# The first two row tiles of a fused GNN and mixture-of-experts kernel in another order

## The diff under test

The scales of x are made per quarter instead of per half. ch is made by ACT straight from x (scale and bias), and x is normalized in place later, for cl only: quarters 0 and 1 by DVE, 2 and 3 by ACT. The four masks of tiles 0 and 1 are made by DVE with one comparison each. Tile 0 has its mask sums in a PSUM bank of its own and gets no u pass: high @ cl and mask @ cl are added last, in 64 matmuls behind tile 1's first three passes, so its scale is needed only for its sums. Tile 1's passes run without tile 0's u pass between them.

```diff
+        macc0 = PS[:, 7, :]
...
             def cur_high(g):
-                act.wait_ge(ln_ready[g], 1)
-                sl = slice(g * LNT, (g + 1) * LNT)
-                act.activation(ch[:, sl, 0:D], xall[:, sl, :], ACT.Copy).then_inc(ch_ready, 1)
+
+                act.wait_ge(stats_ready, g + 1)
+                for t in range(g * LNT, (g + 1) * LNT):
+                    ins = act.activation(ch[:, t, 0:D], xall[:, t, :], ACT.Identity, bias=shift[:, t:t + 1],
+                                         scale=rstd[:, t:t + 1])
+                ins.then_inc(ch_ready, 1)
...
-            positive(0, 0)
-            make_mask(0, 0)
+            x_root(0)
+            cur_high(0)
             make_high(0, 0)
-            x_root(0)
-            norm(0)
-            cur_high(0)
+            x_root(1)
             cur_high(1)
-            positive(0, 1)
-            make_mask(0, 1)
+            x_root(2)
             make_high(0, 1)
-            x_root(1)
+            cur_high(2)
+            x_root(3)
+            cur_high(3)
+            make_high(1, 0)
+            make_high(1, 1)
             norm(2)
-            cur_high(2)
-            cur_high(3)
-            for t in range(NT):
-                if t > 0:
-                    make_high(t, 0)
-                    make_high(t, 1)
+            count_root(1)
+            make_diag(1)
+            norm(3)
+            positive(2, 0)
+            copy_spread(1)
+            make_mask(2, 0)
+            positive(2, 1)
+            make_mask(2, 1)
+            count_root(0)
+            scale_mask_sums(0)
+            scale_mask_sums(1)
+            weight_high(0)
+            weight_high(1)
+            for t in range(2, NT):
+                make_high(t, 0)
+                make_high(t, 1)
...
+            def make_mask(t, h):
+                n = 2 * t + h
+                dve.wait_ge(adj_in[n % 4], 16)
+                dve.tensor_scalar(mu[t][h], adj_sb[:, n % 4, :], 0.0, None, ALU.is_gt).then_inc(mask_ready, 1)
...
             group_stats(0)
+            group_scales(0)
             group_stats(1)
-            group_scales(0)
-            norm(1)
+            group_scales(1)
+            make_mask(0, 0)
             make_low(0, 0)
             group_stats(2)
+            group_scales(2)
             group_stats(3)
-            group_scales(1)
-            norm(3)
+            group_scales(3)
+            make_mask(0, 1)
             make_low(0, 1)
-            for g in range(LNG):
-                cur_low(g)
-            for t in range(NT):
-                if t > 0:
-                    make_low(t, 0)
+            make_mask(1, 0)
+            make_low(1, 0)
+            make_mask(1, 1)
+            make_low(1, 1)
+            norm(0)
+            cur_low(0)
+            counts(1)
+            norm(1)
+            cur_low(1)
+            head_scale(1)
+            cur_low(2)
+            cur_low(3)
+            for h in range(2):
+                add_mask(1, h)
+            for h in range(2):
+                add_high(1, h)
+            counts(0)
+            head_scale(0)
+            residual(0)
+            weight_low(0)
+            weight_low(1)
+            for t in range(2, NT):
+                make_low(t, 0)
                 counts(t)
...
+            def cur_low_passes():
+
+                for jt in range(NT):
+                    if jt % LNT == 0:
+                        pe.wait_ge(cl_ready, jt // LNT + 1)
+                    h, jj = divmod(jt, UJ)
+                    s = slice(jj * P, (jj + 1) * P)
+                    a = pe.matmul(acc[0][:, 0:D], high[0][h][:, s], cl[:, jt, :], start=False, stop=(jt == NT - 1))
+                    m = pe.matmul(macc0[:, 0:D], mu[0][h][:, s], cl[:, jt, :], start=False, stop=(jt == NT - 1))
+                a.then_inc(acc_done, 1)
+                m.then_inc(mask_done, 1)
...
-                    spread_scales(0, 0)
+                    return
+                if first and r == 1:
+                    for h in range(2):
+                        mask_pass(0, 1, h)
+                    for h in range(2):
+                        high_pass(0, 1, h)
+                    for h in range(2):
+                        low_pass(0, 1, h)
+                    spread_scales(0, 1)
+                    cur_low_passes()
                     return
```

More of the change, by code:

```diff
@@ L428, in _ @@
             sp.wait_ge(acc_done, NT)
-            sp.wait_ge(u_ready, 2 * NT)
+            sp.wait_ge(u_ready, 2 * (NT - 1))
             for e in range(HE + 2, E):
@@ L545, in norm @@
             def norm(g):
-                act.wait_ge(stats_ready, g // 2 + 1)
                 for t in range(g * LNT, (g + 1) * LNT):
@@ L553, in cur_high, with x_root @@
             def cur_high(g):
-                act.wait_ge(ln_ready[g], 1)
-                sl = slice(g * LNT, (g + 1) * LNT)
-                act.activation(ch[:, sl, 0:D], xall[:, sl, :], ACT.Copy).then_inc(ch_ready, 1)
-            def x_root(half):
-                tiles = slice(2 * half * LNT, 2 * (half + 1) * LNT)
-                act.wait_ge(x_var_ready, half + 1)
+                act.wait_ge(stats_ready, g + 1)
[3 more added lines that the diff above has]
+                ins.then_inc(ch_ready, 1)
+            def x_root(g):
+                tiles = slice(g * LNT, (g + 1) * LNT)
+                act.wait_ge(x_var_ready, g + 1)
                 act.activation(root[:, tiles], var[:, tiles], ACT.Ln).then_inc(x_log_ready, 1)
-                act.wait_ge(x_log_ready, half + 1)
+                act.wait_ge(x_log_ready, g + 1)
                 act.activation(root[:, tiles], root[:, tiles], ACT.Exp, scale=-0.5).then_inc(x_root_ready, 1)
@@ L571, in make_mask @@
             def make_mask(t, h):
-                act.wait_ge(positive_ready, 2 * t + h + 1)
+                act.wait_ge(positive_ready, 2 * (t - 2) + h + 1)
                 act.activation(mu[t % 4][h], mu[t % 4][h].bitcast(BF16), ACT.Sign).then_inc(mask_ready, 1)
@@ L578, in make_high @@
                 wait(act, low_done, t - 1)
-                wait(act, u_ready, 2 * (t - 1))
+                if t == 2:
+                    act.wait_ge(acc_done, 1)
+                wait(act, u_ready, 2 * (t - 2))
                 act.activation(high[t % 2][h], adj_sb[:, n % 4, :], ACT.Copy, scale=ADJ_UP).then_inc(high_ready, 1)
@@ L584, in count_root, with make_diag @@
                 b = slice(t % 2, t % 2 + 1)
-                act.wait_ge(cnt_ready, t + 1)
+                n = t + 1 if t > 1 else 2 - t
+                act.wait_ge(cnt_ready, n)
                 act.activation(cnt_root[:, b], cnt[:, b], ACT.Ln, scale=1 / (CUR_UP * ADJ_UP ** 2)
                                ).then_inc(cnt_log_ready, 1)
-                act.wait_ge(cnt_log_ready, t + 1)
+                act.wait_ge(cnt_log_ready, n)
                 act.activation(cnt_root[:, b], cnt_root[:, b], ACT.Exp, scale=-0.5).then_inc(cnt_root_ready, 1)
-                act.wait_ge(cnt_root_ready, t + 1)
-                wait(act, spread_ready, t)
+            def make_diag(t):
+                b = slice(t % 2, t % 2 + 1)
+                act.wait_ge(cnt_root_ready, t + 1 if t > 1 else 1)
+                wait(act, spread_ready, t - 1)
                 act.activation(diag[:, :], ident16[:, :], ACT.Identity, scale=cnt_root[:, b]).then_inc(diag_ready, 1)
             def copy_spread(t):
-                act.wait_ge(spread_ready, t + 1)
-                wait(act, scaled_ready, 2 * t)
+                act.wait_ge(spread_ready, t)
+                wait(act, scaled_ready, 2 * (t - 1))
                 act.activation(scale_row[:, :], spread, ACT.Copy).then_inc(scale_row_ready, 1)
@@ L602, in scale_mask_sums @@
                 b = t % 2
-                act.wait_ge(hscale_ready, t + 1)
+                act.wait_ge(hscale_ready, max(t + 1, 2))
                 wait(act, num_ready, t - 1)
-                act.activation(mask_sums[:, b, 0:D + 1], macc[b][:, 0:D + 1], ACT.Identity,
+                act.activation(mask_sums[:, b, 0:D + 1], (macc[b] if t else macc0)[:, 0:D + 1], ACT.Identity,
                                scale=hscale[:, b:b + 1]).then_inc(mask_sums_ready, 1)
@@ L662, in _ @@
                 count_root(t)
+                make_diag(t)
                 if t + 1 < NT:
@@ L767, in group_stats, with group_scales @@
                     count_step(dve.bn_stats(stats[:, t, :], xall[:, t, :]))
-            def group_scales(half):
-                tiles = slice(2 * half * LNT, 2 * (half + 1) * LNT)
+            def group_scales(g):
+                tiles = slice(g * LNT, (g + 1) * LNT)
                 after()
@@ L775, in group_scales @@
                 dve.tensor_scalar(var[:, tiles], mv[:, tiles, 1], EPS, None, ALU.add).then_inc(x_var_ready, 1)
-                dve.wait_ge(x_root_ready, half + 1)
+                dve.wait_ge(x_root_ready, g + 1)
                 then(newton_step(rstd[:, tiles], var[:, tiles], newton[:, tiles], root[:, tiles]))
@@ L789, in make_low @@
```

(60 more changed lines are left out.)

## The computation

```python
# x: (4096, 256) f32, adj: (4096, 4096) f32, almost all zero
c = layernorm(x)
mask = adj > 0
head = mask / max(sqrt(sum(mask * mask, -1)), 1e-12)      # one scale per row
inc = adj + head
x = x + (inc @ c) / sum(inc, -1)
# then: x + a mixture of 8 experts with 2 per row (256 -> 1024 -> 256) on layernorm(x)
```

## Where the time went without the edit

| | before |
|---|---|
| median of 3 runs | 1012.77 us (1011.01 to 1013.6) |
| profiled execution: its own time | 1013.56 us |
| profiled execution: span | 1011.8 us |
| PE busy | 921.8 us (91%) |
| DVE busy | 738.5 us (73%) |
| ACT busy | 626.0 us (62%) |
| PE busy from 0 to 20 / 50 to 60 / 60 to 100 us | 0.00 / 7.02 / 39.11 us |
| ACT busy from 60 to 100 us | 39.52 us |
| granted clock of PE from 40 to 45 / 45 to 50 us | 0.60 / 0.71 |

### One profiled run, no edit

The page is one execution under the profiler, slowest core; times in us unless marked ns, Lnnn a source line. Parts: engine busy times, 40 slices in busy tenths (PEclk is TensorE's granted clock), DMA queues, the critical chain, the costliest instruction groups (busy, mean ns, idle before and its releaser), DMA issues.

```text
span 1011.8 us, 25076 instructions
## 1 busy us (share of the span) xinstructions
PE 921.8 (91%) x8452; PEld 814.0 (80%) x8453; DVE 738.5 (73%) x1526; ACT 626.0 (62%) x834; POOL 305.9 (30%) x239
## 2 busy tenths in 40 slices
PE   0789999999999999999996797999999999999993
PEld 0478888888888888888885686898889899888883
DVE  5889989899998999989994563555555565665561
ACT  4799888898888998888953332333443443443340
POOL 1000002205031040401305264545545445445532
PEclk9899999999999999999997898999999999999997
DMA  9636647777768877678619732323223233233222
GB/s 340 214 133 209 229 158 241 196 260 214 243 223 213 277 193 259 198 249 278 170 43 366 210 38 39 54 42 52 47 46 52 47 47 49 49 47 46 53 38 26
DMA packets 63452, 148.93 MB, mean 147 GB/s; under 512 B 13872, under 2 KB 40752, under 8 KB 53552
## 3 DMA queue, kind: packets, MB, share of 16 engines
q1 hardware_dynamic: 46304, 127.54, 39.6%
q0 software_dynamic: 17104, 20.85, 13.0%
HBM read 116.25 MB, written 32.11 MB: 147 GB/s over the span
## 4 chain that ended last, share of the span: by engine, by line
PE 73%; issue 8%; DMA 6%; ACT 5%; POOL 3%; DVE 3%; SPq 0%; POOLq 0%; ACTq 0%; DVEq 0%
PE PS L1136 9%; PE PS L1155 9%; PE PS L1166 9%; PE PS L1148 7%; PE PS L1306 6%; PE PS L1307 6%; PE PS L1308 6%; PE PS L1273 6%; PE PS L1274 6%; PE PS L1275 6%; DMA out<-stage,dest 2%; POOL table L478 2%; PE PS L1288 2%; DMA stage_h<-xn_rows,tok 1%; PE PS L1194 1%
## 5 line engine op out<-in xcount | busy, mean ns | idle before, releaser
L686 ACT ACTIVATE R<-PS,b 128x256 f32<-128x256 f32 x312 | 131.0, 471 | 260.5 <-PE PS L1275 260.5
L512 POOL DMA_INDIRECT out<-stage,dest x78 | 132.6, 1700 | 207.0 <-DMA out<-stage,dest 114.1
L478 POOL DMA_INDIRECT table<-entry,slots x64 | 91.5, 1430 | 277.2 <-DVE slots L912 259.8
L1273 PE MATMUL PS<-R,W 128*128 128x256 f16 x624 | 170.8, 274 | 3.4 <-DMA W<-w_split 2.2
L1306 PE MATMUL PS<-W,R 128*128 x624 | 171.6, 275 | 0.7 <-issue 0.7
L1307 PE MATMUL PS<-W,R 128*128 x624 | 171.5, 275 | 0.0
L1308 PE MATMUL PS<-W,R 128*128 x624 | 171.4, 275 | 0.0
L1274 PE MATMUL PS<-R,W 128*128 128x256 f16 x624 | 170.7, 274 | 0.0
L1275 PE MATMUL PS<-R,W 128*128 128x256 f16 x624 | 170.7, 274 | 0.0
L788 DVE SCALAR_TENSOR_TENSOR W<-W 128x2048 f16<-128x2048 f32 x64 | 146.0, 2285 | 5.5 <-ACT W L580 5.2
L569 ACT ACTIVATE W<-W 128x2048 bf16<-128x2048 f32 x64 | 121.7, 1902 | 11.6 <-DMA W<-adj_u 11.6
(11 more groups left out here) (155 smaller groups left out, 1326.8 us busy)
## 6 DMA issues: line engine op xcount, KB each, us to landing
W<-adj_u SPq DMA_DIRECT2D x64, 1024.0 KB, 7.9
stage<-w_all SPq DMA_DIRECT2D x32, 512.0 KB, 5.0
W<-w_split SPq DMA_DIRECT2D x12, 1024.0 KB, 11.3
w_split<-stage_h SPq DMA_DIRECT2D x24, 256.0 KB, 3.2
w_split<-stage_l SPq DMA_DIRECT2D x24, 256.0 KB, 3.5
W<-x SPq DMA_DIRECT2D x4, 1024.0 KB, 10.5
x1t<-x SPq DMA_DIRECT2D x16, 256.0 KB, 3.0
xn_rows<-xnt_hl SPq DMA_DIRECT2D x16, 256.0 KB, 7.5
```

The lines of the kernel that those rows point to most:

```text
L512: pool.indirect_dma_start(out, bass.IndirectOffsetOnAxis(dest[b][:, s:s + 1], 0), y_out[b][:, s, :], None, compute_op=ALU.add).then_inc(y_ ...
L1273: pe.matmul(o, w1h, x_high, start=(c == 0), stop=False)
```

## On the chip

The kernel needs nearly the same time, 0.25% more.

The changed kernel takes 1015.71 us (median of 18 runs, 1013.59 to 1017.65), the kernel before 1013.08 us (18 runs, 1009.34 to 1015.84). The ratio is 1.0025, with a 95% interval of 1.0014 to 1.0037: slower by a quarter of a per cent, about 2.5 us, where 1011.8 us had been forecast with 1015 us as the upper end.

The account below looks back on a forecast made before the run. ACT's chain up to tile 3 was taken to bound the kernel: PE's 3 to 5 us lead becomes waiting, leaving a gain of 0 to 1.5 us. Forecast 1011.8 us, range 1007.5 to 1015; no fuller sum is given.

Parts of the forecast that it names:

- c's high half is earlier: Tile 0's second half: scales per quarter let the last quarter of c's high half be ready near 38 us instead of 43.
- DVE's masks: Four masks of tiles 0 and 1 moved to DVE: estimated 1.2 us per 2048 elements, against 2285 ns for the two-operand form.
- The way to slower that had been named: Masks take 2.28 us each on DVE, ACT reaches tile 2 3 to 4 us later, kernel about 1016 us; slower 0.16.
- PE's lead at tile 2's masks: PE starts tile 2's masks near 63 to 65 us, 3 to 5 us earlier than 68.20.
- that lead is spent as waits of PE for ACT: At tile 3, PE's lead of 3 to 5 us is spent as a longer wait for ACT.
- tile 2's highs: ACT makes them after tile 0's counts, two scaled mask sums and two weight chunk splits: done about 73 us, as before.
- 0 to 1.5 us to gain for the kernel: After tile 3, ACT gives the rest of the kernel about 0 to 1.5 us.
- From there ACT's chain runs without a wait to the copy of the turned rows: From tile 2's highs, about 73 us, ACT never waits until tile 3's copy of the turned rows, 93.75 us before the change.

## Afterwards

### Why the prediction was wrong

The main cause of the slowdown: the change moved the split of the first weight chunk to behind tile 0's now late counts, and SP's list has the chunk's reload, which waits for that split, in front of the loads of tile 3's adj units. SP takes its list in order, so the units were issued at 69.23 us instead of 60.79, and ACT, which would have begun on them at 71.86 us, began at 75.14, against 73.17 before. By tile 3's router product the changed kernel was 2.91 us late, and it was still 2.89 us late at the last router product of the row tiles. With nothing changed but SP's order (tile 3's units ahead of the chunk loads) the changed kernel took 0.9973 of the time before (0.9956 to 0.9991) instead of 1.0025; with nothing but that load held back, the old kernel took 1.0020 (1.0005 to 1.0035).

- Right: c's high half is earlier. PE took up tile 0's second half at 37.53 us (forecast near 38; 42.95 before).
- Right: DVE's masks take 1.22 us for 2048 elements, where 1.2 us had been estimated from a cast's 435 ns for 512. The step between the two numbers isn't given: in proportion 435 ns would make 1.74 us. The way to slower that had been named, masks of 2.28 us on DVE and a kernel of about 1016 us, did not happen; that its 1016 us lies next to the measured 1015.71 us is chance.
- Right in kind, a little low: PE's lead at tile 2's masks was forecast as 3 to 5 us and was 6.1 us (62.13 against 68.20).
- Right: that lead is spent as waits of PE for ACT, since ACT's chain from tile 0's counts to the copy of the turned rows gives the time. With the units in time PE waited 0.21, 2.42 and 1.60 us for ACT; with two more casts on ACT in front of tile 2's highs, which set them back by 1.70 us, the router product of tile 3 came 1.69 us later.
- Right but for 1.4 us: tile 2's highs were forecast to be done at about 73 us, as before, with 0 to 1.5 us to gain for the kernel; they were done at 71.86 us against 73.27. With the units in time the gain at the router product was 1.85 us, just over the forecast.
- **The step that failed** is "From there ACT's chain runs without a wait to the copy of the turned rows". It took the units of adj to be there, as they had been before. The prediction reckons with PE, ACT and DVE; SP's list, which the diff hardly touches, does not come up in it. ACT waited 3.27 us for the unit and, since PE had in turn come late to tile 3's spread, 1.20 us more before 94.69 us. These 4.47 us are nearly all of the 4.76 us between the gain of 1.85 us with the units in time and the loss of 2.91 us. Against the kernel before, ACT began on the unit 1.97 us later and waited 1.20 us instead of 0.26 for the spread: 2.91 us.

PE's clock had a share in this. During the wait of 5.81 us the granted clock fell, and from 76 to 82 us it was 0.50; one half of the high pass took 3.65 us instead of 1.92, and the low pass behind it 4.00 us instead of 3.68. From one spread to the next PE took 16.57 us (77.86 to 94.43). In the old kernel with the unit held, where it ran this stretch at full speed, it took 14.56 us (78.69 to 93.25). With 14.56 us tile 3's spread would have come at 92.42 us, before ACT was done with its mask at 93.49 us, and ACT would not have waited for it. So by this estimate about 1.2 us of the 2.91 us came by way of the clock. The wait that the clock fell in was itself the wait behind the late unit. No run changed the clock alone.

### What to carry to other kernels

When the order of one engine's work is changed, walk through the in-order list of every queue that waits on it, the issuing of loads too: a load that needs nothing from the moved work is held back when a neighbour in its list does. Here it was enough to put the loads that the next tile needs ahead of the one whose wait had become late: tile 3's router product then came 4.76 us earlier. And a lead of PE is worth only what the engine that feeds it next can follow: with the loads in time, PE began tile 2's masks 5.5 us earlier than before (62.66 against 68.20 us), and 1.85 us of that was left at tile 3.

### What was not expected of the hardware

PE's clock did not fall after every wait of the same length. Windows of 2 us with the granted clock (the columns: window, length, busy us and instructions of PE, weight loads, DVE, ACT and POOL, granted clock, DMA share, GB/s), first of the changed kernel with tile 3's units issued ahead of the weight chunks, around the wait of 1.60 us at tile 3's router product:

```profile
92.00:94.00 2.00, 1.46 (x11) 1.33 (x12) 2.00 (x3) 2.00 (x3) 0.00 (x0) 0.85 0.84 269
94.00:96.00 2.00, 2.00 (x11) 1.39 (x10) 1.91 (x3) 2.00 (x3) 0.00 (x0) 0.50 0.73 263
```

and of the old kernel with the unit held, around the same wait, also 1.60 us:

```profile
96.00:98.00 2.00, 1.17 (x11) 1.15 (x12) 2.00 (x2) 2.00 (x4) 0.00 (x0) 1.00 0.92 272
98.00:100.00 2.00, 2.00 (x21) 1.78 (x19) 1.43 (x3) 2.00 (x3) 0.00 (x0) 1.00 0.55 189
```

In the first the low pass behind the wait took 5.29 us, at 0.50 of full speed (1.2 GHz) for a while, in the second 3.68 us at full speed (2.4 GHz). The same changed kernel with two more casts on ACT had such a pass at the same place (5.35 us, behind a wait of 1.59 us). The kernel before, the changed kernel and the old kernel with the unit held have theirs (5.35 us) two tiles later, behind a wait of 1.18 us; the other two have a wait of the same length there (1.18 and 1.17 us) and no slow pass. What decides was not looked into.

The slow pass does cost time, though the distances at tile 3 and at the end of the row tiles don't show it. Tile 5's router product, in the timelines from 80 to 142 us and from 108 to 140 us, first of the kernel before, then of the changed kernel with the units first:

```profile
125.30 1.06 PE L1194 MATMUL PS<-rw,xnT 128*128 128x8 f32 x8 [1.18 <-ACT xnT L631]
...
126.21 5.35 PE L1155 MATMUL PS<-R,W 128*128 128x257 f16 x32
```

```profile
125.10 1.06 PE L1253 MATMUL PS<-rw,xnT 128*128 128x8 f32 x8 [1.18 <-ACT xnT L640]
```

The lead of 1.85 us at tile 3 had shrunk to 0.20 us at tile 5. Then the kernel before had its own slow pass, and at tile 7 (157.59 and 155.72 us) the lead was 1.87 us again. Each of the five kernels has one such pass between tile 3 and tile 7 (an estimate of 1.65 us lost each, from 1.85 less 0.20 us), and from 160 to 520 us the granted clock was 1.00 in all of them. The equal distances at both ends therefore rest on every kernel having paid for it once.
